# Ternary convolution on one core: a new order of the work on a unit, the squares in one operation, and a scale of their own for the outer products

**Profile.** One profiled execution on the slowest core, in us unless ns is written; L12 is line 12 of the kernel. 1 busy time (PEld: TensorE's weight loads), 2 busy tenths in 40 slices (PEclk: granted clock), 3 DMA queues, 4 the chain that ended last, 5 costly groups with the idle time before them and its releaser, 6 DMA issues.

```text
span 831.6 us, 11841 instructions
## 1 busy us (share of the span) xinstructions
PE 771.5 (93%) x4682; PEld 458.8 (55%) x4682; DVE 761.6 (92%) x877; ACT 580.1 (70%) x720; POOL 55.4 (7%) x72
## 2 busy tenths in 40 slices
PE   0075979999999999999999999999999999999998
PEld 0043545556565555556565555656555555655554
DVE  7986989999999999999999999999999999998534
ACT  6796987768776776778676776877677677643322
POOL 0000000000000000000000000000000000000000
PEclk9998989999999999999999999999999999999999
DMA  6422757867776768677766686777676767554555
GB/s 268 155 78 77 173 146 195 221 202 226 199 221 202 182 166 230 203 226 200 217 206 182 164 231 203 226 204 215 202 193 180 208 202 226 138 133 126 147 134 176
DMA packets 24087, 155.65 MB, mean 187 GB/s; under 512 B 2784, under 2 KB 3296, under 8 KB 20064
## 3 DMA queue, kind: packets, MB, share of 16 engines
q0 software_dynamic: 8928, 49.78, 33.7%
q1 hardware_dynamic: 15104, 105.13, 33.2%
HBM read 103.52 MB, written 51.38 MB: 186 GB/s over the span
## 4 chain that ended last, share of the span: by engine, by line
PE 85%; DVE 6%; issue 1%; ACT 1%; DVEq 0%; ACTq 0%
PE PS L931 84%; DVE Z L714 2%; DVE FC L649 1%; DVE GB L662 1%; DVE GB L673 1%; PE PS L902 0%; ACT unread L373 0%; DVE U L693 0%; DVE U L696 0%; DVE U L699 0%; DVE PS_sum L740 0%; DVE U L706 0%; DVE PS L758 0%; DVE U L710 0%; DVE PS L756 0%
## 5 line engine op out<-in xcount | busy, mean ns | idle before, releaser
L931 PE MATMUL PS<-Z,filt 128*128 128x392 f16 (+1 forms) x4608 | 767.1, 328 | 20.6 <-DVE Z L714 20.5
L931 PEld LDWEIGHTS PS<-Z,filt 128*128 128x128 f16 x4608 | 450.5, 98 | 329.1 <-issue 22.9
L714 DVE SCALAR_TENSOR_TENSOR Z<-U,scale,Z 128x1568 f16<-128x1568 f32 (+1 forms) x63 | 163.3, 2618 | 1.7 <-ACT Z L422 1.7
L476 ACT ACTIVATE Y<-PS,bias,alpha 128x784 f32<-128x784 f32 x63 | 63.2, 1003 | 126.7 <-PE PS L931 126.7
L422 ACT ACTIVATE Z<-U,scale 128x1568 f16<-128x1568 f32 (+1 forms) x63 | 136.3, 2213 | 5.0 <-DVE scale L639 3.2
L453 ACT ACTIVATE M<-PS 128x784 f32<-128x784 f32 x64 | 52.1, 814 | 91.1 <-PE PS L931 91.1
L373 ACT ACTIVATE unread<-X,neg_mean 128x1568 f32<-128x1568 f32 x64 | 102.2, 1597 | 3.0
L310 POOL DMA_DIRECT2D Y<-x x62 | 53.7, 866 | 758.2 <-ACT Y L476 746.5
L357 ACT ACTIVATE X<-X 128x3136 f32<-128x3136 f32 x30 | 84.2, 2808 | 0.0
L740 DVE TENSOR_TENSOR PS_sum<-M,PS 128x784 f32<-128x784 f32 x64 | 61.5, 960 | 22.0 <-PE PS L931 22.0
L460 ACT ACTIVATE Y<-Y,bias,alpha 128x784 f32<-128x784 f32 x64 | 66.1, 1032 | 2.9 <-issue 2.3
(11 more groups left out here) (93 smaller groups left out, 283.0 us busy)
## 6 DMA issues: line engine op xcount, KB each, us to landing
X<-x SPq DMA_DIRECT2D x31, 1568.0 KB, 7.5
Y<-x POOLq DMA_DIRECT2D x62, 784.0 KB, 7.0
out<-Y SPq DMA_DIRECT2D x62, 784.0 KB, 3.4
Z<-w SPq DMA_DIRECT2D x3, 768.0 KB, 11.4
X<-x SPq DMA_DIRECT2D x2, 784.0 KB, 4.9
out<-Y SPq DMA_DIRECT2D x3, 392.0 KB, 2.6
out<-Y SPq DMA_DIRECT2D x2, 196.0 KB, 2.3
bias<-b SPq DMA_DIRECT2D x1, 1.0 KB, 12.3
```

What stands on the lines that cost most here:

```text
L476: ins = act.activation(Y[:, k % YSLOTS, 0:TILE:TILE - 1], PS[:, B_Y0:B_Y3 + 1, 0:NPOS], ACT.Relu, bias=bias[:, c:c + 1], scale=alpha[:, :])
L714: dve.scalar_tensor_tensor(z_rows(slot, 1, h, places), source, scale[:, u // 2 % 2, h:h + 1], z_rows(slot, 0, h, places), ALU.mult, ALU.su ...
L931: ins = pe.matmul(PS[:, bank, at:at + e - a], filt[:, i, kw, half, c * P:(c + 1) * P], Z[:, slot, part, half, PLACE[i], a:e], start=fresh ...
```

**Timings so far.**

- time, median of 3 runs: 832.88 us (832.78 to 833.73)
- the profiled execution's own time: 833.65 us
- its span in the profile: 831.6 us
- TensorE busy: 771.5 us, 93%
- VectorE busy: 761.6 us, 92%
- ScalarE busy: 580.1 us, 70%
- granted TensorE clock, mean: 0.991
- chain that ended last: PE 85%, DVE 6%
- HBM traffic: 186 GB/s over the span

**Computes.**

```python
# x: (16, 56, 56, 256) f32, W: (3, 3, 256, 256) f32, b: (256,) f32
def _threshold(w):
    return 0.7 * jnp.mean(jnp.abs(w))

def _compute_alpha(w):
    t = _threshold(w)
    kept = jnp.where(w > t, w, 0.0) + jnp.where(w < -t, w, 0.0)
    kept_abs = jnp.abs(kept)
    n = jnp.sum((kept_abs > 0).astype(w.dtype))
    return jnp.sum(kept_abs) / n

def _ternary(w):
    t = _threshold(w)
    return jnp.sign(jnp.sign(w + t) + jnp.sign(w - t))

def _L0_conv_ref(x, W, b):
    alpha = _compute_alpha(W)
    w_q = alpha * _ternary(W)
    y = jax.lax.conv_general_dilated(x, w_q, window_strides=(1, 1), padding='SAME',
                                     dimension_numbers=('NHWC', 'HWIO', 'NHWC'))
    return jax.nn.relu(y + b)

def _gn(v, G=32, eps=1e-5):
    B_, H_, W_, C_ = v.shape
    g = v.reshape(B_, H_, W_, G, C_ // G)
    m = jnp.mean(g, axis=(1, 2, 4), keepdims=True)
    s = jnp.var(g, axis=(1, 2, 4), keepdims=True)
    return ((g - m) / jnp.sqrt(s + eps)).reshape(v.shape)

x = x + _L0_conv_ref(_gn(x), L0_conv_W, L0_conv_b)
```

**Modification.**

- VectorE makes the inner products of a unit first (row differences, product 3, row pairs, products 1, 4, 2), then the outer ones (tile differences, products 0 and 5). Low parts of a unit follow in the same turn, those of the outer products in the next; the blocks served stand at other places in the turn.
- For units of the second input half, high and low parts of the inner products are made pair by pair, and TensorE waits for one pair at a time. Within a product its matmuls go half by half; in block 0 all of one half's products 3 and 1 go ahead of the other half's.
- The squares of a unit are one operation of 3136 elements, not two of 1568 with two sums.
- The factor -1.5 of outer filters 0 and 5 is put into a scale of the outer parts, `scale_out`.
- The steps of the scale stand at other places, those of image 0 between ternary passes; ScalarE's list is reordered, in the start and in the loop.
- 20 matmuls on a tile of zeros run on TensorE ahead of block 0.

```diff
@@ -175,7 +177,7 @@
 
 
         def inner_turn(u):
-            return u + 3
+            return 3 * (u // 2) + 2 + 2 * (u % 2)
 
         def m2_bank(k):
             return B_M2B if k % 2 else B_M2A
...
                 if unit >= HALVES + XSLOTS:
-                    sp.wait_ge(ba_made, unit - XSLOTS + 1)
-                    sp.wait_ge(squared, 2 * (unit - XSLOTS + 1))
+                    sp.wait_ge(u_out_made, unit - XSLOTS + 1)
+                    sp.wait_ge(squared, unit - XSLOTS + 1)
                 elif unit == 4:
                     sp.wait_ge(lo_in_made, 4)
                     sp.wait_ge(lo_out_made, 1)
                 elif unit >= HALVES:
                     sp.wait_ge(edges_made, unit - HALVES + 1)
-                    sp.wait_ge(squared, 2 * (unit - HALVES + 1))
+                    sp.wait_ge(squared, unit - HALVES + 1)
                 sp.dma_start(X[:, slot].rearrange("p j r e -> p (j r e)"),
                              x[unit % HALVES, :, unit // HALVES].rearrange("p j e -> p (j e)")
                              ).then_inc(x_loaded[slot], 16)
...
@@ -275,13 +277,13 @@
             load(2)
             load(3)
             load(4)
-            for u in range(2, UNITS + 3):
-                for k in (2 * u - 7, 2 * u - 6):
-                    if 0 <= k < BLOCKS:
+            for u in range(2, UNITS):
+                for k in (2 * u - 6, 2 * u - 5):
+                    if k >= 0:
                         store(k)
-                if u + 3 < UNITS:
-                    load(u + 3)
-            for k in range(2 * (UNITS + 3) - 7, BLOCKS):
+                if u + XSLOTS < UNITS:
+                    load(u + XSLOTS)
+            for k in range(2 * UNITS - 6, BLOCKS):
                 store(k)
             for slot in range(YSLOTS):
                 parts = {SUM_DVE % YSLOTS: 1, (BLOCKS - 1) % YSLOTS: 2}
...
@@ -362,17 +359,19 @@
                 act.wait_ge(summed, u + 1)
                 if u >= HALVES:
                     act.wait_ge(dev_made, 2 * (u // 2))
-                    act.wait_ge(squared, 2 * u - 2)
+                    act.wait_ge(squared, u - 1)
                 act.mul(neg_mean[:, h:h + 1], sums[:, h:h + 1], -1.0 / PIXELS).then_inc(neg_made, 1)
 
-            def channel_squares(u, part):
+            def channel_squares(u):
                 h, slot = u % HALVES, x_slot(u)
                 act.wait_ge(neg_made, u + 1)
-                if u or part:
-                    act.wait_ge(squared, 2 * u + part)
-                act.activation(unread[:, :], X[:, slot, part].rearrange("p r e -> p (r e)"),
+                if u:
+                    act.wait_ge(squared, u)
+                if u >= HALVES:
+                    act.wait_ge(spread_made, 2 * (u // 2))
+                act.activation(unread[:, :], X[:, slot].rearrange("p j r e -> p (j r e)"),
                                ACT.Square, bias=neg_mean[:, h:h + 1],
-                               accum_out=squares[:, part, h:h + 1]).then_inc(squared, 1)
+                               accum_out=squares[:, h:h + 1]).then_inc(squared, 1)
 
             def group_mean(i):
                 par = i % 2
...
@@ -393,7 +392,7 @@
             def edges(u):
                 h, slot = u % HALVES, x_slot(u)
                 act.wait_ge(mean_made, u // 2 + 1)
-                act.wait_ge(u_in_made, inner_turn(u - 1))
+                act.wait_ge(u_in_made, inner_turn(u))
                 act.activation(edge(GB, 1, 0), x_edge(slot, 1, 0), ACT.Identity, bias=neg_group[:, h:h + 1])
                 act.activation(edge(GB, 0, TILES - 1), x_edge(slot, 2, TILES - 1), ACT.Identity,
...
@@ -401,48 +400,56 @@
 
             def spreads(i):
                 act.wait_ge(dev_made, 2 * i + 2)
-                act.wait_ge(squared, 4 * i + 4)
-                for part in range(2):
-                    if part:
-                        act.wait_ge(spread_step, 2 * i + 2)
-                    for h in range(HALVES):
-                        ins = act.activation(spread[:, part, h:h + 1], squares[:, part, h:h + 1], ACT.Identity,
-                                             scale=1.0 / PIXELS,
-                                             bias=spread[:, 0, h:h + 1] if part else dev2[:, h:h + 1])
-                        ins.then_inc(spread_made if part else spread_step, 1)
+                act.wait_ge(squared, 2 * i + 2)
+                for h in range(HALVES):
+                    act.activation(spread[:, h:h + 1], squares[:, h:h + 1], ACT.Identity, scale=1.0 / PIXELS,
+                                   bias=dev2[:, h:h + 1]).then_inc(spread_made, 1)
 
             def deviation(i):
                 act.wait_ge(var_avg, i + 1)
                 act.activation(std[:, :], PS[:, B_STATS, VAR_AT:VAR_AT + HALVES], ACT.Sqrt, bias=eps[:, :]
                                ).then_inc(std_made, 1)
 
-            def high(u, places, source, done):
+            def outer_scale(i):
+                act.wait_ge(scale_made, i + 1)
+                act.mul(scale_out[:, i % 2, :], scale[:, i % 2, :], OUTER_FACTOR).then_inc(scale_out_made, 1)
+
+            def high(u, places, source, factor, done):
                 h, slot = u % HALVES, u // 2 % ZSLOTS
+                act.activation(z_rows(slot, 0, h, places), source, ACT.Copy,
+                               scale=factor[:, u // 2 % 2, h:h + 1]).then_inc(done, 1)
+
+            def high_inner(u):
                 act.wait_ge(scale_made, u // 2 + 1)
-                act.activation(z_rows(slot, 0, h, places), source, ACT.Copy,
-                               scale=scale[:, u // 2 % 2, h:h + 1]).then_inc(done, 1)
-
-            def high_inner(u):
-                act.wait_ge(u_in_made, inner_turn(u))
                 if u // 2 >= ZSLOTS:
                     act.wait_ge(m24_done, 4 * (u // 2 - ZSLOTS) + 4)
                 else:
                     act.wait_ge(excess_made, 2)
-                high(u, INNER, U[:, INNER], hi_in_made)
+                if u % 2 == 0:
+                    act.wait_ge(u_in_made, inner_turn(u))
+                    high(u, INNER, U[:, INNER], scale, hi_in_made)
+                    return
+                for g in range(2):
+                    act.wait_ge(u_in_made, inner_turn(u) - 1 + g)
+                    high(u, pair(g), U[:, pair(g)], scale, hi_in_made)
 
             def high_outer(u):
                 act.wait_ge(u_out_made, u + 1)
+                act.wait_ge(scale_out_made, u // 2 + 1)
                 if u // 2 >= ZSLOTS:
                     act.wait_ge(m05_done, 4 * (u // 2 - ZSLOTS) + 4)
-                high(u, OUTER, U[:, OUTER], hi_out_made)
+                high(u, OUTER, U[:, OUTER], scale_out, hi_out_made)
 
             def high_first():
+                act.wait_ge(scale_made, 1)
                 for (half, g), turn in zip(FIRST_INNER, (3, 4, 4, 4)):
                     act.wait_ge(u_in_made, turn)
-                    high(half, pair(g), FIRST_U[half, g], hi_in_made)
+                    high(half, pair(g), FIRST_U[half, g], scale, hi_in_made)
+                outer_scale(0)
+                act.wait_ge(scale_out_made, 1)
                 for half, g in FIRST_OUTER:
                     act.wait_ge(u_out_made, half + 1)
-                    high(half, pair(g), FIRST_U[half, g], hi_out_made)
+                    high(half, pair(g), FIRST_U[half, g], scale_out, hi_out_made)
 
             def copy_m31(k):
                 act.wait_ge(m31_done, k + 1)
@@ -477,20 +484,16 @@
                                      bias=bias[:, c:c + 1], scale=alpha[:, :])
                 ins.then_inc(outer_relu_made if k >= SUM_DVE else relu_made, 1)
 
-            def squares_of(u):
-                channel_squares(u, 0)
-                channel_squares(u, 1)
-
             def sum_and_mean(u):
                 channel_sum(u)
                 channel_mean(u)
 
             warm_up()
             sum_and_mean(0)
-            squares_of(0)
+            channel_squares(0)
             sum_and_mean(1)
             group_mean(0)
-            squares_of(1)
+            channel_squares(1)
             sizes()
             spreads(0)
             signs(0)
@@ -498,78 +501,58 @@
             signs(1)
             signs(2)
             high_first()
-            outer_filters()
             sum_and_mean(2)
+            sum_and_mean(3)
+            copy_m31(0)
+            channel_squares(2)
+            channel_squares(3)
+            group_mean(1)
+            spreads(1)
             sum_excess()
-            copy_m31(0)
-            sum_and_mean(3)
-            group_mean(1)
+            copy_m31(1)
+            deviation(1)
+            count_kept()
             edges(2)
-            count_kept()
-            squares_of(2)
-            copy_m31(1)
+            high_inner(2)
             act.wait_ge(b_loaded, 16)
             act.wait_ge(alpha_step, 3)
             relu_inner(0)
-            squares_of(3)
-            spreads(1)
-            deviation(1)
             relu_outer(0)
-
-            high_inner(2)
```

(341 more changed lines are left out.)

1 line of the change is left out of this document (removed).

**Outcome.** Change in run time: +0.58%.

The changed kernel takes 838.26 us (838.18 to 838.32, 5 runs), the kernel before 833.12 us beside it: a ratio of 1.0058, 95% interval 1.0043 to 1.0073, so 0.6% slower, about 5 us. The span of the profiled execution grows from 831.6 to 836.6 us.

A forecast was written before the change was run, and what follows sets the result against it. TensorE was taken to bound the kernel in its middle, so gains lay in the start: 2.2 + 1.9 + 7.5 + 4.6 + 1.9 - 9 = 9 us faster, giving 824 us, range 818 to 831.

The forecast's parts named there:

- the first 110 us: Start of the kernel: nearly all that can be won lies here, as TensorE's matmuls run almost without a break from about 117 us.
- an earlier first matmul: Start, block 0: one low part awaited, not two, and shorter low parts; first real matmul at about 43.2 us, 2.2 us won.
- the idle matmuls: Ahead of block 0 on TensorE: they should spare block 0 its slow beginning, 1.9 us won.
- the spreads: Start, image 1: TensorE's 7.5 us wait goes, as the squares stand ahead of two long passes over the weights.
- the low part of the second image: Start, unit 3: the 4.56 us wait and 1.9 us of slow matmuls behind it should go, low parts coming pair by pair.
- new waits: Start: block 0's copy 1.8 us, weight count 2.5, block 1's sums about 3, image 2 1.5; near 9 us lost.
- VectorE must keep up: Later, in the loop: a unit takes VectorE 23.5 us, half a microsecond idle; 144 matmuls take TensorE 23.6 us.
- The case given for slower: VectorE's joints, if costing 0.5 us a unit beyond the margin, lose 14 us over 28 units: 838 us; slower 0.09.

**Why the prediction was wrong.**

The forecast was 824 us, 9 us faster, in a range of 818 to 831; the kernel takes 838.26 us, 5 us slower.

**The main cause.** In the changed kernel VectorE and ScalarE hand work back and forth once an image, and that loop takes 48.83 us where TensorE's matmuls of an image took 47.50 us before. In the turn of an even unit ScalarE starts the high inner part when VectorE has made the scale, and then has 13.7 us of work in its fixed list, the sum and the squares of a later unit among it (2.80 and 2.91 us), before the outer ReLU and the high outer part that VectorE needs are done. VectorE waits 0.51, 0.66 and 0.44 us there, 1.61 us an image; from the scale to its next work of its own pass 13.88 us, and 34.95 us without a wait follow. With the squares alone moved behind those two, and nothing else changed, the kernel took 821.65 us, TensorE had no wait left in the loop, and an image took 47.55 us: 13 x 1.28 us = 16.6 us, the whole of 838.26 - 821.65. What counts is the length of ScalarE's stretch: with the squares in two operations again it was 0.44 us longer, an image took 0.43 us more and the kernel 845.18 us; with the edges taken ahead of the high part it was 0.55 us shorter, an image took 0.56 us less and the kernel 831.10 us.

**What the forecast had of the start was right in kind and short in size.** It said that nearly all that could be won lay in the first 110 us, and named 2.2 us for an earlier first matmul, 1.9 us for the idle matmuls, 7.5 us for the spreads, 4.6 us and 1.9 us for the low part of the second image, less 9 us of new waits: 9 us. At 130 us TensorE was 74 matmuls ahead, 12.1 us. Term by term:

- The first real matmul came at 43.98 us instead of 45.37, 1.4 us and not 2.2. The 20 idle matmuls, 6.11 us long, ran until then; without them, in the kernel with the squares moved, it came at 43.30 us.
- With the idle matmuls the first 48 real ones took 8.04 us, and without them 10.11 us, 2.1 us and not 1.9.
- The 7.5 us wait for the spreads went, and with it slow matmuls that the sum had left out: 120 of them had taken 21.58 us where 19.7 us would do, 1.9 us.
- The wait of 4.56 us for the low part went, and 36 matmuls behind it had taken 8.78 us where 5.9 us would do, 2.9 us and not 1.9.
- The new waits were 0.87, 2.03 and 3.19 us, and 120 matmuls around the last took 4.9 us more than at the full clock: 11.0 us. They stand in place of two waits of the kernel before, 0.89 and 1.53 us, so 8.6 us more, near the 9 us of the forecast.

Together that makes 11.8 us, near the 12.1 us.

**The idle matmuls: 1.9 us forecast, nothing found.** Left out, with the squares moved, the time was 821.63 us against 821.65; in the changed kernel itself they were not left out. They do speed block 0 up: its 48 matmuls take 8.04 us with them and 10.11 us without. But block 1 can't start before ScalarE has copied block 0's banks, and that copy stands behind VectorE's last low part of image 0, at 52 us; block 1 starts at 53.13 us with them and at 53.38 us without. At 78 us TensorE has waited 4.87 us for VectorE in both. The trace shows both levels of TensorE's clock, 1.2 and 2.4 GHz: before the change a matmul took 0.339 us right behind the wait of 4.56 us at 108.74 us, with a granted clock of 0.50 from 108 to 112 us, and 0.164 us later on, at 1.00. The Trainium skill, page "TensorE: Matmul & The Clock Gate", section "Part 1: The HAM clock gate", says that the clock falls to half when the array is idle and comes back under sustained work; the trace agrees with these two levels.

**The step that failed: "VectorE must keep up".** It set VectorE's 23.5 us a unit, half a microsecond idle, against TensorE's 23.6 us for 144 matmuls, and asked only whether VectorE's own work would grow by more than the margin. The work did grow, by less: leaving out its three waits, VectorE took 48.83 - 1.61 = 47.22 us an image, against 47.50 less 1.1 us idle, or 46.4, before, 0.4 us more a unit. That still fits into TensorE's 47.50 us. What the step left out was what VectorE waits for: the new order on ScalarE puts 13.7 us between the scale and the high outer part, and a wait in an engine that is 98% busy is not paid from anybody's slack. The waits, 1.61 us an image, were a term that the forecast put at nothing.

**The case given for slower had the right time by luck, and the wrong reason.** It said 838 us if the new joints, each an operation of VectorE followed at once by what reads it, cost 0.5 us more a unit than the margin holds. Undoing two of them a unit, the ones behind the row differences and behind the row pairs, gave 831.59 us, 6.7 us less, so they cost 0.12 us each, 0.49 us an image, a quarter of a microsecond a unit. They count because they lie in VectorE's part of the loop. They are not enough: the kernel with the squares moved has all of them and is 12 us faster than the one before.

**How TensorE's wait misleads.** The profile puts its 13 waits of 1.04 us down to the group mean of the next image. Taken one product later, those waits became 13 waits of 1.1 us for a served block, the image stayed at 48.83 us, and the time was 836.47 us. The wait shows where TensorE runs up against the slower loop, not what makes it slow.

What stays open: how far the kernel with the squares moved can still fall. VectorE's list takes 47.54 us an image there, a wait of 0.51 us for the edges among it, and TensorE's took 47.50 us before the change; taking the edges ahead as well was not run.

**What to carry to other kernels.**

When two engines are both above 95% busy, a margin counted from busy times isn't one: follow one turn of the new order through both lists, from each thing handed over to the next one handed back, and compare the length of that loop with the pace of the bounding engine. In an engine's fixed list, put what others wait for ahead of what is only needed a turn later; here moving one 2.9 us operation behind two short ones was worth 16.6 us, three times what the whole change lost. If a wait moves when its neighbour moves and the period stays, look for the loop elsewhere. And before you speed up a stretch of the bounding engine, look at the first waits behind it: they can take all that is won.

**What the hardware showed beside that.**

A joint on VectorE costs 0.12 us. Row differences are followed by product 3, which waits for them, 1.82 us after their start in the changed kernel; before the change a low part that didn't need them followed after 1.70 us:

```profile
398.56 1.78 DVE L635 TENSOR_TENSOR FC<-X 128x1568 f32<-128x1568 f32 x1
...
400.38 0.97 DVE L685 SCALAR_TENSOR_TENSOR U<-FC 128x784 f32<-128x784 f32 x1
```

```profile
412.72 1.78 DVE L649 TENSOR_TENSOR FC<-X 128x1568 f32<-128x1568 f32 x1
414.42 5.23 DVE L714 SCALAR_TENSOR_TENSOR Z<-U,scale,Z 128x3136 f16<-128x3136 f32 x2
```

Two such joints a unit taken away were worth 6.7 us. The Trainium skill, page "VectorE: DVE Perf Modes", section "The DRAIN you can't avoid", says that a chain of eight copies took the same with a semaphore after each as with one at the end. For an operation that waits for the one directly ahead this case differs by 0.12 us each, and the measurement decides.

One squares operation of 3136 elements takes ScalarE 2.91 us and one of 1568 elements 1.60 us, each with 0.19 us for its sum, and the split cost 0.43 us an image in the turn that counts. The Trainium skill, page "ScalarE: Activation LUTs", section "What ACT_TABLE_LOAD costs", gives about 280 ns + 0.833 ns an element for an operation with a bias from a tile, 2.89 and 1.59 us by that estimate; the trace agrees.
